# Combine weights of an expert layer: by repeated-row transfers from DRAM in place of a TensorE product

**Trace summary.** One profiled execution on the slowest core, in us unless ns is written; L12 is line 12 of the kernel. 1 busy time (PEld: TensorE's weight loads), 2 busy tenths in 40 slices (PEclk: granted clock), 3 DMA queues, 4 the chain that ended last, 5 costly groups with the idle time before them and its releaser, 6 DMA issues.

```text
span 1396.4 us, 16190 instructions
## 1 busy us (share of the span) xinstructions
PE 1248.0 (89%) x5968; PEld 779.7 (56%) x5968; DVE 819.4 (59%) x1690; ACT 478.7 (34%) x866; POOL 179.3 (13%) x121
## 2 busy tenths in 40 slices
PE   5689988998958899999999999679899999889996
PEld 1243343444436677777777777533344443358885
DVE  3465575655766665564655646547576868644444
ACT  0024444545422222222222222112464646653221
POOL 5421131201021010110100100240001010110000
PEclk9668999978568999999999999866898999999999
DMA  6631323231013010110100000071434345000000
GB/s 216 89 62 41 68 41 58 57 46 38 1 37 115 1 38 1 38 37 1 37 1 1 0 1 0 1 138 41 89 52 92 62 89 121 21 1 1 16 16 31
DMA packets 36686, 62.69 MB, mean 45 GB/s; under 512 B 8160, under 2 KB 18432, under 8 KB 35200
## 3 DMA queue, kind: packets, MB, share of 16 engines
q1 hardware_dynamic: 36608, 61.67, 19.6%
HBM read 44.19 MB, written 17.46 MB: 44 GB/s over the span
## 4 chain that ended last, share of the span: by engine, by line
PE 71%; DVE 13%; DMA 5%; SPq 3%; POOL 3%; ACT 2%; issue 2%; DVEq 0%; POOLq 0%; ACTq 0%
PE bank L1247 22%; PE bank L1257 13%; PE bank L1194 8%; PE bank L1209 8%; PE bank L1134 6%; PE bank L1175 4%; DMA ks<-park 4%; DVE mx L937 3%; PE bank L1289 3%; SPq L467 2%; PE bank L1159 2%; PE bank L1238 2%; DMA park<-st_lo 1%; PE bank L1219 1%; DVE stats L727 1%
## 5 line engine op out<-in xcount | busy, mean ns | idle before, releaser
L937 DVE TENSOR_REDUCE mx<-bank 128x1 f32<-128x307 f32 (+1 forms) x512 | 271.7, 576 | 103.7 <-PE bank L1175 102.4
L636 ACT ACTIVATE probs<-bank 128x512 f32<-128x512 f32 (+1 forms) x448 | 247.9, 593 | 194.8 <-PE bank L1194 191.8
L1175 PE MATMUL bank<-ks,qs 48*128 48x308 f32 (+1 forms) x512 | 191.7, 455 | 40.3 <-DMA ks<-park 23.1
L1194 PE MATMUL bank<-qs,ks 64*128 64x512 f32 (+1 forms) x448 | 181.8, 513 | 18.6 <-ACT probs L636 18.6
L677 ACT ACTIVATE silu<-bank 128x512 f32<-128x512 f32 x96 | 57.4, 598 | 340.7 <-PE bank L1247 340.7
L1194 PEld LDWEIGHTS bank<-qs,ks 64*128 64x128 f32 (+1 forms) x448 | 69.5, 188 | 186.8 <-ACT probs L636 118.9
L1002 DVE TENSOR_TENSOR prod<-bank,silu 128x512 f32<-128x512 f32 x96 | 66.4, 692 | 175.7 <-PE bank L1289 175.5
L1247 PE MATMUL bank<-x_th,m_hi 128*128 128x512 f32 x384 | 153.4, 400 | 0.0
L1247 PE MATMUL bank<-x_th,m_lo 128*128 128x512 f32 x384 | 152.4, 397 | 0.0
L1247 PE MATMUL bank<-x_tl,m_hi 128*128 128x512 f32 x384 | 151.0, 393 | 0.0
L1175 PEld LDWEIGHTS bank<-ks,qs 48*128 48x128 f32 x512 | 98.7, 213 | 84.5 <-DVE mx L937 44.3
(11 more groups left out here) (171 smaller groups left out, 1741.1 us busy)
## 6 DMA issues: line engine op xcount, KB each, us to landing
qs<-park SPq DMA_DIRECT2D x96, 128.0 KB, 4.3
m_raw<-in_moe SPq DMA_DIRECT2D x8, 1152.0 KB, 5.2
park<-st_hi SPq DMA_DIRECT2D x24, 256.0 KB, 2.0
park<-st_lo SPq DMA_DIRECT2D x24, 256.0 KB, 2.3
ks<-park SPq DMA_DIRECT2D x48, 128.0 KB, 7.1
ks<-park SPq DMA_DIRECT2D x48, 76.8 KB, 6.1
f_raw<-in_ffn SPq DMA_DIRECT2D x1, 3072.0 KB, 10.4
x_t<-in_x_t SPq DMA_DIRECT2D x4, 512.0 KB, 8.0
```

Of the source, the lines that this page charges most:

```text
L636: nc.scalar.activation(probs[0:n, s % P_RING, :], score_b[s % SCORE_N][0:n, :], ACT.Exp, scale=HD ** -0.5).then_inc(L.exp_done, 1)
L937: V.reduce_max(mx[:, par, qt, h:h + 1], max_b[n % MAX_N][:, first:], AX).then_inc(L.max_done, 1)
L1175: mm(max_b[n % MAX_N][:, first:], qs[b % 2][rows, h // 2, qt * P:(qt + 1) * P], ks[b % 2][rows, h // 2, first:], start=True, stop=True).th ...
L1194: mm(score_b[s % SCORE_N][0:n, :], ks[b % 2][rows, h // 2, at:at + n], qs[b % 2][rows, h // 2, :], start=True, stop=True).then_inc(L.score ...
```

**Starting point.**

| | before |
|---|---|
| time, median of 3 runs | 1398.12 us |
| span of the profiled execution | 1396.4 us |
| TensorE busy | 1248.0 us (89%) |
| VectorE busy | 819.4 us (59%) |
| ScalarE busy | 478.7 us (34%) |
| GpSimd busy | 179.3 us (13%) |
| DMA, hardware queue | 61.67 MB, 19.6% of 16 engines |

**Reference program.**

```python
combine = jnp.zeros((T, NUM_EXPERTS), dtype=x.dtype)
combine = combine.at[jnp.arange(T)[:, None], topi].add(routing_weights)

def expert_step(acc, xs):
    w_gu, w_d, c_e = xs
    gu = x @ w_gu.T
    g, u = jnp.split(gu, 2, axis=-1)
    h = jax.nn.silu(g) * u
    acc = acc + h @ w_d.T * c_e[:, None]
    return (acc, None)
out, _ = jax.lax.scan(expert_step, jnp.zeros_like(x), (gate_up_proj, down_proj, combine.T))
```

**Patch.** The weights of a block, transposed to 32 rows of 512, are written to DRAM, and for each unit two transfers fetch the rows of its experts, each repeated over the partitions that belong to it, into one of four buffers in SBUF. VectorE multiplies by that buffer. The combine product, its selection matrices with their loads and conversions, the second copy of the weights and their high and low split are gone. The up bank is free after `prod` instead of `hid`. The first two groups are taken in another order of blocks, which puts the fourth block of the first group behind the first of the second group.

```diff
+CSLOTS = 4
+MOE_ORDER = [(0, 0), (0, 1), (0, 2), (1, 0), (0, 3), (1, 1), (1, 2), (1, 3)] + \
+    [(n, blk) for n in range(2, GROUPS) for blk in range(B)]
...
+def group_end(n):
+    return G_CH * (max(k for k, (g, _) in enumerate(MOE_ORDER) if g == n) + 1)
...
-        s_raw = [place(f"s_raw{i}", [2 * E_N, G_CH * P], f32) for i in range(2)]
-        s_r = [place(f"s_r{i}", [2 * E_N, G_CH * P], f32r) for i in range(2)]
+        c_t = [place(f"c_t{i}", [E_N, T], f32) for i in range(3)]
...
-        c_t = place("c_t", [2 * E_N, B * T], f32r)
+        c_wide = [place(f"c_wide{i}", [P, T], f32) for i in range(CSLOTS)]
...
+        park_c = nc.dram_tensor("park_c", (B, E_N, T), f32).ap()
...
             def load_group(n, j):
                 sp.dma_start(m_raw[j][:], moe_d[n]).then_inc(moe.raw[j], 16)
-                sp.dma_start(s_raw[j][:], sel_d[n]).then_inc(moe.raw[j], 16)
+            def park_weights(blk):
+                sp.wait_ge(moe.ct_done, blk + 1)
+                sp.dma_start(park_c[blk], c_t[blk % 3][:]).then_inc(moe.ct_parked[blk], 16)
+            def widen(u):
+                n, blk = MOE_ORDER[u // G_CH]
+                ch = u % G_CH
+                if u < 2 * B * G_CH:
+                    sp.wait_ge(moe.ct_parked[blk], 16)
+                if u >= CSLOTS:
+                    sp.wait_ge(moe.hid_done, u - CSLOTS + 1)
+                cut = (ch + 1) * E_I - ch * P
+                for lo, hi, e in ((0, cut, ch), (cut, P, ch + 1)):
+                    sp.dma_start(c_wide[u % CSLOTS][lo:hi, :],
+                                 park_c[blk, GROUP * n + e].partition_broadcast(hi - lo)).then_inc(moe.wide[u % CSLOTS], 16)
...
             load_group(1, 1)
-            sp.wait_ge(ln_done, B)
-            sp.dma_start(w1[:], w1_d).then_inc(ld_w1, 16)
-            for dst, src in ((bv, bv_d), (bo, bo_d), (dsc, dsc_d)):
-                sp.dma_start(dst[:], src.partition_broadcast(P)).then_inc(ld_w1, 16)
-            for n in range(2, GROUPS):
-                sp.wait_ge(moe.w_lo, n - 1)
-                sp.wait_ge(moe.w_sel, n - 1)
-                load_group(n, n % 2)
+            for blk in range(B - 1):
+                park_weights(blk)
+            for u in range(GROUPS * B * G_CH):
+                if u == MOE_PARK:
+                    park_weights(B - 1)
+                widen(u)
+                if u == MOE_PARK:
+                    sp.wait_ge(ln_done, B)
+                    sp.dma_start(w1[:], w1_d).then_inc(ld_w1, 16)
+                    for dst, src in ((bv, bv_d), (bo, bo_d), (dsc, dsc_d)):
+                        sp.dma_start(dst[:], src.partition_broadcast(P)).then_inc(ld_w1, 16)
+                if u % (B * G_CH) == B * G_CH - 1 and u // (B * G_CH) + 2 < GROUPS:
+                    n = u // (B * G_CH) + 2
+                    sp.wait_ge(moe.w_lo, n - 1)
+                    load_group(n, n % 2)
...
-                link(V.reduce_sum(comb[:, ts, 0:E_N], pick[:], AX))
-                V.tensor_copy(comb[:, ts, E_N:], comb[:, ts, 0:E_N]).then_inc(moe.comb_done, 1)
-
-            def spread_lo(blk):
-                sl = slice(blk * T, (blk + 1) * T)
-                dve.wait_ge(moe.ct_hi, blk + 1)
-                V.tensor_tensor(c_t[E_N:, sl], spread_b[blk][E_N:2 * E_N, :], c_t[E_N:, sl].bitcast(f32),
-                                ALU.subtract).then_inc(moe.ct_done, 1)
+                V.reduce_sum(comb[:, ts, :], pick[:], AX).then_inc(moe.comb_done, 1)
...
-                V.tensor_copy(s_r[j][:], s_raw[j][:]).then_inc(moe.w_sel, 1)
...
-                    if u % (B * G_CH) == G_CH and u // (B * G_CH) + 1 < GROUPS:
-                        convert(u // (B * G_CH) + 1)
+                    for n in range(1, GROUPS):
+                        if u == (G_CH if n == 1 else group_end(n - 2) + G_CH):
+                            convert(n)
...
-                    V.tensor_tensor(hid[u % 2][:], prod[u % 2][:], comb_b[:], ALU.mult).then_inc(moe.hid_done, 1)
+                    dve.wait_ge(moe.wide[u % CSLOTS], 32 * (u // CSLOTS + 1))
+                    V.tensor_tensor(hid[u % 2][:], prod[u % 2][:], c_wide[u % CSLOTS][:], ALU.mult).then_inc(moe.hid_done, 1)
...
                     if u >= 2:
-                        pe.wait_ge(moe.hid_done, u - 1)
+                        pe.wait_ge(moe.prod_done, u - 1)
                     products(moe, up_b[u % 2][:], m_hi[j], m_lo[j],
-                             lambda k: slice(G_UP + (k * G_CH + ch) * P, G_UP + (k * G_CH + ch + 1) * P), xs, None)
-                    if u >= 1:
-                        pe.wait_ge(moe.hid_done, u)
-                    mm(comb_b[:], s_r[j][:, ch * P:(ch + 1) * P], c_t[:, xs], start=True, stop=True) \
-                        .then_inc(moe.u_ready, 1)
+                             lambda k: slice(G_UP + (k * G_CH + ch) * P, G_UP + (k * G_CH + ch + 1) * P), xs, moe.u_ready)
```

More of the change, by code:

```diff
@@ L262, in build @@
         pick = place("pick", [P, NT, E_N, TOP], f32)
-        comb = place("comb", [P, TILES, 2 * E_N], f32)
+        comb = place("comb", [P, TILES, E_N], f32)
         r_a = place("r_a", [P, NT], f32)
@@ L295, in build @@
         park_m = nc.dram_tensor("park_m", (2, 2, 8, T), f32).ap()
+        park_c = nc.dram_tensor("park_c", (B, E_N, T), f32).ap()
         bank = [ctx.enter_context(nc.psum_tensor(f"bank{i}", [P, T], f32)) for i in range(8)]
         score_b, max_b, pv_b, misc_b = bank[0:SCORE_N], bank[SCORE_N:5], bank[5], bank[6:8]
-        gate_b, up_b, comb_b, side_b, acc_b = bank[0:2], bank[2:4], bank[4], bank[5], bank[6:8]
+        gate_b, up_b, side_b, acc_b = bank[0:2], bank[2:4], bank[5], bank[6:8]
         f_up_b = (bank[2], bank[5])
@@ L372, in build @@
         moe.ct_ready = sem("moe_ct_ready")
-        moe.ct_hi = sem("moe_ct_hi")
         moe.ct_done = sem("moe_ct_done")
+        moe.ct_parked = [sem(f"moe_ct_parked{i}") for i in range(B)]
+        moe.wide = [sem(f"moe_wide{i}") for i in range(CSLOTS)]
         moe.w_hi = sem("moe_w_hi")
         moe.w_lo = sem("moe_w_lo")
-        moe.w_sel = sem("moe_w_sel")
         moe.g_ready = sem("moe_g_ready")
@@ L409, in build @@
         spread_b = [bank[2], bank[3], bank[2], side_b]
-        MOE_SPLIT, MOE_LOGITS, MOE_CHOOSE, MOE_SPREAD = 3, 5, 6, 8
+        MOE_SPLIT, MOE_LOGITS, MOE_CHOOSE, MOE_SPREAD, MOE_PARK = 3, 5, 6, 8, 12
         FFN_SPLIT = 10
@@ L575, in weigh, with spread @@
                 nc.scalar.activation(prob[:], logit[:], ACT.Exp).then_inc(moe.r_exp, 1)
-            def spread_hi(blk):
+            def spread(blk):
+                if blk >= 3:
+                    act.wait_ge(moe.ct_parked[blk - 3], 16)
                 act.wait_ge(moe.ct_ready, blk + 1)
-                nc.scalar.activation(c_t[:, blk * T:(blk + 1) * T], spread_b[blk][0:2 * E_N, :], ACT.Copy) \
-                    .then_inc(moe.ct_hi, 1)
+                nc.scalar.activation(c_t[blk % 3][:], spread_b[blk][0:E_N, :], ACT.Copy).then_inc(moe.ct_done, 1)
             def attention(L):
@@ L656, in attention @@
                     if kind == "spread":
-                        spread_hi(b)
+                        spread(b)
                     if kind == "out":
@@ L671, in _ @@
                 if u == MOE_SPREAD:
-                    spread_hi(B - 1)
+                    spread(B - 1)
                 if u < units:
@@ L799, in place_weights @@
                 link(last)
-                link(V.reduce_sum(comb[:, ts, 0:E_N], pick[:], AX))
-                V.tensor_copy(comb[:, ts, E_N:], comb[:, ts, 0:E_N]).then_inc(moe.comb_done, 1)
-            def spread_lo(blk):
-                sl = slice(blk * T, (blk + 1) * T)
-                dve.wait_ge(moe.ct_hi, blk + 1)
-                V.tensor_tensor(c_t[E_N:, sl], spread_b[blk][E_N:2 * E_N, :], c_t[E_N:, sl].bitcast(f32),
-                                ALU.subtract).then_inc(moe.ct_done, 1)
+                V.reduce_sum(comb[:, ts, :], pick[:], AX).then_inc(moe.comb_done, 1)
             def convert(n):
                 j = n % 2
-                dve.wait_ge(moe.raw[j], 32 * (n // 2 + 1))
+                dve.wait_ge(moe.raw[j], 16 * (n // 2 + 1))
                 if n >= 2:
-                    dve.wait_ge(moe.down_done, B * G_CH * (n - 1))
+                    dve.wait_ge(moe.down_done, group_end(n - 2))
                 V.tensor_copy(m_hi[j][:], m_raw[j][:]).then_inc(moe.w_hi, 1)
-                V.tensor_copy(s_r[j][:], s_raw[j][:]).then_inc(moe.w_sel, 1)
             def ffn_convert(ch):
@@ L842, in attention @@
                         place_weights(b)
-                    if kind == "spread":
-                        spread_lo(b)
                     if kind == "convert":
@@ L975, in _ @@
                     k = (u - 3) // G_CH
-                    rows = NT * (k % B)
+                    blk = MOE_ORDER[k][1]
+                    rows = NT * blk
                     dve.wait_ge(moe.down_done, G_CH * (k + 1))
@@ L984, in _ @@
                         dve.wait_ge(moe.acc_read, k + 1)
```

(37 more changed lines are left out.)

**Outcome.** Change in run time: -3.2%.

The kernel takes 1353.74 us (median of 4 runs, 1347.45 to 1362.26) against 1398.61 us before (median of 4 runs). The ratio is 0.9682 with a 95% interval of 0.9635 to 0.9729: about 45 us faster, 38 to 51 us by the interval. A ratio leaves out executions more than 1.5% above the fastest of their kernel, so it can differ a little from the quotient of two medians.

What follows compares the result with a forecast made beforehand. The prediction took TensorE to bound the expert stage, busy 403.75 of 405 us. From 1398 us it took 51 us for the combine product and 1 us for routing, gave back 4 us as waiting: 1350 us, range 1342 to 1366.

Steps and rivals of the forecast that it cites:

- Step 1: Expert stage, up to down products: removing the combine product saves 0.53 us in each of 96 units, 51 us.
- Step 2: First ten units of the expert stage, where TensorE also waits for VectorE's routing work: 4 us of the gain return as waiting.
- 175 us of slack: VectorE in the expert stage, 475 to 880 us: its second product, now reading only SBUF, has 175 us to spare.
- Step 3: Expert stage: two transfers a unit, 256 KB, stay off the path; landing 4.3 us, four buffers lead by over 12 us.
- The way to 1763 us: Expert-stage queue passes transfers singly at 4.3 us: unit 8.6 us, kernel 1763 us; chance of slower by over 1% 0.08.
- The 1 us from less routing work: Before the expert stage: VectorE's smaller routing work gives 1 us.

**Why the prediction was right, and where it missed.**

The forecast was 1350 us; measured were 1353.74 us. The gain forecast for the combine product was too small (51 us, measured 58.6) and the waits taken off it were too small as well (4 us, measured 15.4). That the two errors nearly cancel, so that the time came out this close, is luck; that TensorE sets the pace and the transfers stay off its path was read rightly.

**The main cause.** TensorE sets the pace of the expert stage, and the combine product cost it 0.61 us in each of the 96 units, 58.6 us in all: the unit fell from 4.79 to 4.18 us. Of the 0.61 us only 0.23 us is the product's own pass. The other 0.38 us belongs to its shape: a product of 64 rows among products of 128 rows. A 64-row product put back into the kernel after, without any wait, made the unit 4.79 us again and the kernel 1389.11 us; one with 128 rows made the unit 4.41 us and the kernel 1367.23 us (the kernel before took 1395.82 us beside these two). The kernel before with its own product padded to 128 rows (64 rows of zeros in the selection matrix) took 1368.05 us against 1398.74 us. The change did not pay mainly by moving a multiplication from TensorE to the DMA queues; it paid mainly by taking out a change of row count on either side of that multiplication.

In the trace the cost shows as weight loads (of the operand that TensorE holds during a product) that no longer run ahead: with the 64-row product put back, both the load of that product and the load of the next one begin together with their product, after 0.35 and 0.24 us in which the load unit waits for nothing that is recorded. The page "TensorEngine Tiling (Array Packing)" of the Trainium skill says, under "Key Properties", that a change of tiling mode drains the TensorE; its list "Available Configurations" has tiles of 64 rows apart from 128 rows without row tiling. The 0.38 us and the late loads fit that. The runs show that the row count makes the price; that a drain is what costs it, they do not show separately.

**Step 1, the product leaves the path at 0.53 us a unit: right in kind, too small.** It was read as the step from the last up product to the first down product, 0.75 against 0.22 us. But the delay went one step further: in the kernel before the second down product started 0.22 us behind the first (650.67 to 650.89), where 0.12 us is the step in the kernel after (640.94 to 641.06).

```profile
650.89 0.28 PE L1257 MATMUL bank<-m_hi,h_lo 128*128 128x256 f32 x1
```

The price of a product must be read up to where the spacing is normal again, or as the difference of whole units: 0.61 us, 58.6 us instead of 51 us.

**Step 2, 4 us return as waiting in the first ten units: wrong in size and in place, it was 15 us.** The waits of TensorE for VectorE in the stage rose from 16.3 to 31.7 us. The waits that the forecast meant, in the first ten units, where VectorE also has routing and layer norm to do, did not grow: they are 11.7 us before and 11.4 us after. What came instead are 11.6 us in seven waits, one behind each conversion of a group's weights by GpSimd (1.7 us in the first ten units, 9.9 us in the six later groups), and 4.1 us at the end of the stage, where three waits behind VectorE's layer norm grew from 4.7 to 8.7 us.

The step that failed is the one that put later waits at nothing: VectorE's second multiplication "now reads only SBUF", but VectorE "has 175 us of slack". With both operands in SBUF that multiplication stands still while GpSimd converts a group's weights: 4.17 us instead of 0.69 us. And slack over a stretch is no slack in the one unit where it is needed: the split of the low part follows on the same engine before TensorE's down products can start, and TensorE waited 1.65 us in each of six groups. With those six conversions cut to 32 of 2304 columns the waits vanished and the kernel took 1339.93 us; the same cut in the kernel before, where that multiplication read PSUM, changed nothing measurable (ratio 0.9984, 0.9947 to 1.002). The "GPSIMD Engine Reference" of the Trainium skill states, under "Specifications", that GpSimd's SBUF interfaces are shared with VectorE and that contention arises with VectorE instructions that have two SBUF inputs. This trace agrees: the first multiplication of the unit, with one operand in PSUM, ran at 0.69 us inside a conversion, and the second did not.

The moved operand is only part of it, and the shorter unit the larger part as far as the runs can tell. The low split always read SBUF twice and was caught before too, for up to 3.76 us, but a unit of 4.79 us hid that. The wait of TensorE in each of the six later groups:

| kernel | unit | second multiplication reads | wait |
|---|---|---|---|
| before | 4.79 us | PSUM and SBUF | 0 |
| after, with a 64-row product added | 4.79 us | SBUF twice, takes 3.56 us | 0 |
| before, its product padded to 128 rows | 4.41 us | PSUM and SBUF | 0.58 us |
| after, with a 128-row product added | 4.41 us | SBUF twice, takes 3.96 us | 0.99 us |
| after | 4.18 us | SBUF twice, takes 4.17 us | 1.65 us |

At 4.41 us the wait is 0.58 us without the moved operand and 0.99 us with it, in two kernels that differ in other things too. How much of the 1.65 us the operand makes at 4.18 us was not run.

**Step 3, the transfers stay off the path: held.** They landed 2.7 to 2.9 us after their issue (median), at most 5.8 us, and no idle time of the multiplication that reads them ended with a transfer. With the transfers running and a 64-row product added to the kernel after, the unit is as long as in the kernel before, so they cost TensorE nothing there. The way to 1763 us, a queue that passes one transfer at a time at 4.3 us each, did not come about.

**The 1 us from less routing work** can't be told from the differences between executions ahead of the stage; it stays open.

**The sum.** 58.6 us less 15.4 us of new waits is 43 us; the traces show 41.2 us in the stage. The granted clock does not make up the difference: it was below 1.00 in some stretches of the stage in both kernels, before mostly near its start and after mostly near its end, and cost some 8.0 us before and 8.5 us after (an estimate: TensorE's busy time in windows of 1 us, times what the clock lacked to 1.00). The rest was not traced, and neither the new order of the first two groups nor the earlier release of the up bank was run alone. The times show 45 us, 38 to 51 us by the interval.

**What to carry to other kernels.**

Before a small product is moved to another engine, look at the spacing of its neighbours: if it has another row count than they have, padding it with rows of zeros may bring most of the gain for a few lines, here 31 of 45 us by the medians. When an operand of a VectorE instruction moves from PSUM to SBUF, look for GpSimd work that runs at the same time; the busy share of VectorE does not show that cost. And count slack per unit and per wait, not over a stretch, above all when the change itself shortens the unit: a stall that was always there can come out from behind it, 0.58 us a group in the padded kernel before.

**What the runs showed of the hardware.**

A product with half the rows was the dearer one: 64 rows added 0.61 us to a unit, 128 rows 0.23 us.

VectorE's multiplication with two SBUF operands, which takes 0.69 us, did not share with GpSimd's 5.15 us instruction but stood still: it began 1.04 us behind GpSimd in one group and 1.54 us in another, and in both it ended 0.55 or 0.56 us after GpSimd did (durations 4.66 and 4.17 us).

The windows view of the kernel after, behind its two waits of 1.99 and 1.98 us, which ended at 824.39 and 840.74 us (columns as above: length, busy us of TensorE, of its weight loads, VectorE, ScalarE and GpSimd, then the granted clock):

```profile
825.00:830.00 5.00, 5.00 (x21) 4.25 (x20) 1.29 (x2) 0.96 (x2) 0.00 (x0) 0.66 0.29 100
830.00:838.00 8.00, 8.00 (x48) 7.09 (x47) 5.77 (x16) 1.85 (x4) 1.25 (x2) 1.00 0.13 35
...
842.00:846.00 4.00, 4.00 (x14) 3.22 (x13) 0.78 (x2) 0.93 (x2) 0.00 (x0) 0.57 0.00 0
846.00:850.00 4.00, 4.00 (x25) 3.53 (x24) 2.92 (x5) 0.57 (x2) 0.00 (x0) 1.00 0.00 0
```

Behind each of them the granted clock fell for some microseconds, to 0.66 and 0.57 of these stretches, so for most of each at the lower of its two levels (1.2 GHz), although TensorE was busy throughout; behind the second, eight products took 3.40 us (842.28 to 845.68) instead of 1.84 us at 0.23 us each. The six waits of 1.65 us left no such trace: the granted clock from 470 to 800 us was 1.00. But neither did the same two waits, 1.99 us each, in the kernel after with its last six conversions cut to 32 columns. There they ended at 800.38 and 815.16 us, and the clock stayed at 1.00:

```profile
800.00:806.00 6.00, 5.62 (x36) 5.13 (x37) 3.09 (x6) 1.57 (x3) 0.00 (x0) 1.00 0.29 87
...
815.00:822.00 7.00, 6.83 (x41) 6.17 (x42) 4.08 (x8) 1.35 (x3) 0.00 (x0) 1.00 0.00 0
```

So a wait of this length was followed by a lower clock in one execution and not in another; what decides it stays open.
